# Second layer's experts: gate and up products with the weights stationary, and each tile's gate and up weights loaded from DRAM to a ring of eight

**Trace summary.** How to read it: one execution, slowest core, us unless ns; L and a number is a source line. 1 busy time by engine, 2 the same in 40 slices (tenths; PEclk the granted TensorE clock), 3 DMA queues, 4 the chain that set the end, 5 groups by cost and what they waited for, 6 DMA issues and landing times. The chain is left out here.

```text
span 783.2 us, 15890 instructions
## 1 busy us (share of the span) xinstructions
PE 655.6 (84%) x5159; PEld 506.3 (65%) x5159; DVE 529.1 (68%) x1116; ACT 482.3 (62%) x1180; POOL 329.9 (42%) x330
## 2 busy tenths in 40 slices
PE   4477887669999999997797988888888699799990
PEld 2355666458788887885675777776767456566660
DVE  8777898875779789976555677877878443133332
ACT  3456676557788878883554788777687534244440
POOL 4357877860306023300141545476485414423332
PEclk9858899869999999999999899999999999899995
DMA  4696555111999995203000111130210101111106
GB/s 128 141 246 152 115 114 106 21 57 47 228 168 173 174 166 89 55 1 93 1 0 1 50 51 45 51 104 19 82 41 12 39 22 49 52 37 37 40 23 162
DMA packets 121597, 62.52 MB, mean 80 GB/s; under 512 B 66083, under 2 KB 109990, under 8 KB 121393
## 3 DMA queue, kind: packets, MB, share of 16 engines
q1 hardware_dynamic: 95856, 45.71, 25.6%
q10 hardware_dynamic: 23392, 11.60, 9.8%
q0 software_dynamic: 2272, 4.24, 1.6%
HBM read 41.11 MB, written 19.83 MB: 78 GB/s over the span
## 5 line engine op out<-in xcount | busy, mean ns | idle before, releaser
L1023 DVE TENSOR_TENSOR b_in_lo<-b_inner,b_in_hi 128x512 fp32r<-128x512 f32 x128 | 99.1, 812 | 36.1 <-ACT b_in_hi L952 35.9
L964 ACT ACTIVATE b_inner<-b_up,b_b_now 128x512 f32<-128x512 f32 x128 | 87.4, 686 | 29.6 <-PE b_up L677 28.1
L1683 POOL TENSOR_TENSOR f_prob<-f_expd,f_rtotal 128x512 f32<-128x512 f32 x64 | 66.6, 1041 | 75.8 <-DVE f_rtotal L1894 73.3
L1826 ACT ACTIVATE f_expd<-f_s,f_negmax 128x128 f32<-128x128 f32 x256 | 90.6, 378 | 11.7 <-DVE f_negmax L1886 11.7
L557 POOL TENSOR_TENSOR a_prob<-a_expd,a_rtotal 128x1024 f32<-128x1024 f32 x32 | 76.0, 2374 | 35.4 <-DVE a_rtotal L489 19.9
L952 ACT ACTIVATE b_in_hi<-b_inner 128x512 fp32r<-128x512 f32 x128 | 79.8, 632 | 0.0
L2058 POOL DMA_INDIRECT expert_rows<-d_y,qk x39 | 38.0, 974 | 88.9 <-DVE d_y L2201 78.9
L2194 DVE TENSOR_TENSOR d_inner<-d_relu,d_u 128x512 f32<-128x512 f32 x39 | 26.8, 688 | 65.4 <-PE d_u L2086 64.0
L668 POOL TENSOR_TENSOR b_w_hi<-b_w,b_zeros 128x512 fp32r<-128x512 f32 x14 | 21.6, 1542 | 109.7 <-DMA b_w<-in_W_dram 64.1
L1734 PE MATMUL f_t<-ident,f_prob 128*128 128x128 f32 x256 | 42.5, 290 | 23.5 <-POOL f_prob L1683 22.6
L1826 ACT ACTIVATION_READ_ACCUMULATOR f_expd<-f_s,f_negmax 128x1 f32 x256 | 56.1, 219 | 0.0
(11 more groups left out here) (280 smaller groups left out, 1694.6 us busy)
## 6 DMA issues: line engine op xcount, KB each, us to landing
routed_rows<-b_empty ACTq DMA_DIRECT2D x1, 8385.0 KB, 94.8
b_gate_rows<-gate_rows SPq DMA_DIRECT2D x8, 1024.0 KB, 14.8
kn<-k_parts SPq DMA_DIRECT2D x16, 288.0 KB
qn<-q_parts SPq DMA_DIRECT2D x16, 288.0 KB
b_w<-in_W_dram SPq DMA_DIRECT2D x14, 256.0 KB, 16.2
qk<-routed_rows SPq DMA_DIRECT2D x39, 65.0 KB, 1.8
qk<-in_Wg_dram SPq DMA_DIRECT2D x8, 256.0 KB, 2.8
qk<-in_Wu_dram SPq DMA_DIRECT2D x8, 256.0 KB, 3.0
```

What stands on the lines that cost most here:

```text
L964: a.activation(inner[:, k % 2, c, :], up_ps[:, c, :], ACT.Gelu, bias=b1_now[:, b, c:c + 1]).then_inc(innered, 1)
L1023: v.tensor_tensor(in_lo[:, k % 2, c, :], inner[:, k % 2, c, :], in_hi[:, k % 2, c, :].bitcast(F32), ALU.subtract).then_inc(in_lo_done, 1)
L1683: g.tensor_tensor(prob[:, q % 2, :, :], expd[:, q, :, :], rtotal[:, q, :].unsqueeze(2).broadcast_to([P, HQ, T]), ALU.mult).then_inc(probed, 1)
L1826: ins = a.activation(expd[:, q, j, :], s_ps[:, q, j, :], ACT.Exp, bias=negmax[:, q, j:j + 1], accum_out=total[:, q, j:j + 1])
```

**Timings so far.**

- time, median of 3 (lowest to highest): 780.54 us (779.92 to 781.52)
- profiled execution: its time, its span: 785.01 us, 783.2 us
- TensorE (matmul) busy over the span: 655.6 us, 84%
- TensorE weight load busy: 506.3 us, 65%
- VectorE, ScalarE, GpSimd busy: 68%, 62%, 42%
- DMA, mean over the span: 80 GB/s
- largest lines of the chain that ended last: d_y_ps L2102 4%, d_u L2086 4%, d_g L2082 4%, d_innerT_ps L2094 2%

**Reference program.**

```python
x = x + L0_xattn(layernorm(x), ctx)
x = x + L0_ffn(layernorm(x))      # 8 experts, top 2, gelu, computed densely
x = x + L1_xattn(layernorm(x), ctx)
x = x + L1_ffn(x)

def L1_ffn(x):                    # T = 2048, D = 128, E = 8, K = 2, DFF = 512
    logits = einsum('td,ed->te', xt, Wr)
    scores = softmax(logits)
    k_scores, k_ids = top_k(scores, 2)
    k_w = k_scores / (k_scores.sum() + eps)
    combine = sum(one_hot(k_ids, E) * k_w[..., None], axis=1)
    g = einsum('td,efd->etf', xt, Wg)
    u = einsum('td,efd->etf', xt, Wu)
    h = relu(g) * u
    out_e = einsum('etf,edf->etd', h, Wd)
    return einsum('te,etd->td', combine, out_e)
```

**Patch.** In the second layer's experts:

- Gate and up are computed with a block of 128 columns of the weights as the stationary operand and the turned rows (128 columns) as the moving one, four such products each. They come out already turned, so the four turns of the product and ScalarE's copy of them are gone, and the pipeline is one step shorter.
- Gate and up weights no longer lie in SBUF for each expert. Each tile loads those of its expert, 128 x 1024 float32 (512 KB), into a slot of a ring of eight. SyncE issues the loads of tiles 0 and 1 at the end of the attention block, ScalarE the others, four tiles ahead, after reading the expert's place from the table. Only the down weights are loaded during the attention, in one transfer per expert.
- The last group's router turns stand one step later in TensorE's order.

In the first layer's experts the last of the router's logits and the turn of its weights stand later, and VectorE's part is split in two.

```diff
@@ first layer's experts, TensorE and VectorE
-                            for j in range(NG):
+                            for j in range(NG - 1):
                                 gate.tensor_logits(t, tr_ps[:, 0, :], xnT, ln.xnT_done, j)
+                        if first(e) and k == 1:
+                            gate.tensor_logits(t, tr_ps[:, 0, :], xnT, ln.xnT_done, NG - 1)
...
-                        if first(e) and k == 1:
+                        if first(e) and k == 2:
                             gate.tensor_turn(t, tr_ps[:, 1, :], ident[:])
...
+                            if first(e) and k == 1 and c == 1:
+                                gate_scores()
@@ end of the attention block, SyncE
                 for i in range(AHEAD):
                     load_tile(sp, keep, i)
+                    if i < 2:
+                        load_weights(sp, io, keep, i)
@@
+def load_weights(eng, io, keep, i):
+
+    at = eng.value_load(keep["route"].column_entry(i), min_val=0, max_val=(E - 1) * WIDE)
+    eng.dma_start(tile_weights(keep)[:, i % RING, :], io["Wgud"][:, bass.ds(at, 2 * FF)]).then_inc(keep["wgu_in"][i % RING], 16)
@@ load_expert
-    sp.dma_start(here[:, 0:FF], io["Wg"][e]).then_inc(done, 16)
-    sp.dma_start(here[:, FF:2 * FF], io["Wu"][e]).then_inc(done, 16)
-    sp.dma_start(here[:, 2 * FF:].rearrange("p (k d) -> p k d", k=KF),
-                 io["Wd"][e].rearrange("(k p) d -> p k d", p=P)).then_inc(done, 16)
+    sp.dma_start(here[:, 2 * FF:], io["Wgud"][:, e * WIDE + 2 * FF:e * WIDE + WIDE]).then_inc(done, 16)
@@ experts_layer1, TensorE
-                def up(i, at):
+                def up(i):
                     t.wait_ge(rowsT_done, i + 1)
+                    t.wait_ge(wgu_in[i % RING], 16 * (i // RING + 1))
                     if i >= 2:
                         t.wait_ge(relued, i - 1)
-                    t.matmul(g_ps[:, i % 2, :], rowsT[:, i % 2, :], wts[:, bass.ds(at, FF)],
-                             start=True, stop=True).then_inc(gated, 1)
+                    for c in range(KF):
+                        ins = t.matmul(g_ps[:, i % 2, c * T:c * T + T], wgu[:, i % RING, c * P:c * P + P], rowsT[:, i % 2, :],
+                                       start=True, stop=True, skip_group_check=True)
+                    ins.then_inc(gated, 1)
...
-                def turn_inner(i):
...
-                    for c in range(KF):
-                        ins = t.transpose(innerT_ps[:, c * T:c * T + T], inner[:, i % 2, c * P:c * P + P], ident[:])
-                    ins.then_inc(inner_turned, 1)
...
                     route_step(i, 0)
-                    if 0 <= i - 1 < TILES:
-                        turn_inner(i - 1)
-                    if i >= 2:
-                        down(i - 2, where[i - 2])
+                    if i:
+                        down(i - 1, where[i - 1])
                     route_step(i, 1)
@@ experts_layer1, ScalarE
+                def next_weights(i):
+                    wait_table(a, i)
+                    if i >= RING:
+                        a.wait_ge(upped, i - RING + 1)
+                    load_weights(a, io, keep, i)
...
+                next_weights(2)
                 copy_rows(0)
-                for i in range(TILES + 1):
+                next_weights(3)
+                for i in range(TILES):
                     if i + 1 < TILES:
                         copy_rows(i + 1)
-                    if i < TILES:
-                        rectify(i)
+                    rectify(i)
+                    if i + 4 < TILES:
+                        next_weights(i + 4)
                     route_step(i, 0)
-                    if i >= 1:
-                        copy_inner(i - 1)
                     route_step(i, 1)
```

More of the change, by code:

```diff
@@ L975, in body @@
                             rows.scalar(a, tr_ps, NG - 1)
+                        if first(e) and unit == 2 * KF - 1:
                             gate.scalar_exp(a)
-                        if first(e) and unit == 2 * KF + 1:
+                        if first(e) and unit == 3 * KF + 1:
                             gate.scalar_turned(a, tr_ps[:, 1, :])
@@ L993, in _, with gate_scores @@
                 ln.normalise(v, x, NG - 1)
-                def gate_weights():
+                def gate_scores():
                     v.wait_ge(small_in, 48)
@@ L1008, in gate_weights @@
                                                  gate.top[:, :, 1:2].broadcast_to([P, NB, E]), ALU.is_ge))
+                def gate_weights():
                     v.wait_ge(gate.exped, 1)
@@ L1954, in tile_rows, with tile_weights @@
     return flat[:, E * WIDE:E * WIDE + RING * ROW].rearrange("p (b c) -> p b c", b=RING)
+def tile_weights(keep):
+    flat = keep["qk"][:, 0, :, :, :].rearrange("p n c t -> p (n c t)")
+    return flat[:, 0:RING * WIDE].rearrange("p (b f) -> p b f", b=RING)[:, :, 0:2 * FF]
+def load_weights(eng, io, keep, i):
+    at = eng.value_load(keep["route"].column_entry(i), min_val=0, max_val=(E - 1) * WIDE)
+    eng.dma_start(tile_weights(keep)[:, i % RING, :], io["Wgud"][:, bass.ds(at, 2 * FF)]).then_inc(keep["wgu_in"][i % RING], 16)
 def load_tile(sp, keep, i):
@@ L1985, in experts_layer1 @@
         rows, rows_in = tile_rows(keep), keep["rows_in"]
+        wgu = tile_weights(keep)
         rowsT = sb("rowsT", [P, 2, T])
-        relu, inner = sb("relu", [P, 2, FF]), sb("inner", [P, 2, FF])
+        relu = sb("relu", [P, 2, FF])
         innerT = sb("innerT", [P, 2, KF, T])
@@ L1993, in experts_layer1 @@
         turn_ps = ctx.enter_context(nc.psum_tensor("d_turn", [P, GT], F32))
-        innerT_ps = ctx.enter_context(nc.psum_tensor("d_innerT_ps", [P, GT], F32))
         route_ps = ctx.enter_context(nc.psum_tensor("d_route_ps", [P, GT], F32))
@@ L1999, in experts_layer1 @@
         gated, upped, relued, innered = sem("gated"), sem("upped"), sem("relued"), sem("innered")
-        inner_turned, innerT_done, downed, y_done = sem("inner_turned"), sem("innerT_done"), sem("downed"), sem("y_done")
+        downed, y_done = sem("downed"), sem("y_done")
+        wgu_in = keep["wgu_in"]
         picked_in = [sem(f"picked_in{k}") for k in range(NG)]
@@ L2076, in turn_rows, with down @@
                     t.transpose(turn_ps[:, 0:T], rows[:, b, 0:D], ident[:]).then_inc(rows_turned, 1)
-                def up(i, at):
+                def up(i):
                     t.wait_ge(rowsT_done, i + 1)
+                    t.wait_ge(wgu_in[i % RING], 16 * (i // RING + 1))
                     if i >= 2:
                         t.wait_ge(relued, i - 1)
-                    t.matmul(g_ps[:, i % 2, :], rowsT[:, i % 2, :], wts[:, bass.ds(at, FF)],
-                             start=True, stop=True).then_inc(gated, 1)
+                    for c in range(KF):
+                        ins = t.matmul(g_ps[:, i % 2, c * T:c * T + T], wgu[:, i % RING, c * P:c * P + P], rowsT[:, i % 2, :],
+                                       start=True, stop=True, skip_group_check=True)
+                    ins.then_inc(gated, 1)
                     if i >= 2:
                         t.wait_ge(innered, i - 1)
-                    t.matmul(u_ps[:, i % 2, :], rowsT[:, i % 2, :], wts[:, bass.ds(at + FF, FF)],
-                             start=True, stop=True).then_inc(upped, 1)
-                def turn_inner(i):
-                    t.wait_ge(innered, i + 1)
-                    if i:
-                        t.wait_ge(innerT_done, i)
-                    for c in range(KF):
-                        ins = t.transpose(innerT_ps[:, c * T:c * T + T], inner[:, i % 2, c * P:c * P + P], ident[:])
-                    ins.then_inc(inner_turned, 1)
-                def down(i, at):
-                    t.wait_ge(innerT_done, i + 1)
+                    for c in range(KF):
+                        ins = t.matmul(u_ps[:, i % 2, c * T:c * T + T], wgu[:, i % RING, FF + c * P:FF + c * P + P], rowsT[:, i % 2, :],
+                                       start=True, stop=True, skip_group_check=True)
+                    ins.then_inc(upped, 1)
+                def down(i, at):
+                    t.wait_ge(innered, i + 1)
                     if i:
@@ L2106, in route_step @@
                 def route_step(i, late):
-                    if (i, late) == (0, 1):
+                    if (i, late) == (1, 0):
                         route.tensor_turn(t, route_ps, last, 0, GB)
-                    if (i, late) == (1, 0):
+                    if (i, late) == (1, 1):
                         t.wait_ge(route.xnT_done, last + 1)
@@ L2123, in _ @@
                 where = {}
-                t.wait_ge(keep["wts_in"], 16 * 3 * E)
+                t.wait_ge(keep["wts_in"], 16 * E)
                 turn_rows(0)
-                for i in range(TILES + 2):
+                for i in range(TILES + 1):
                     if i < TILES:
@@ L2131, in _ @@
                             turn_rows(i + 1)
-                        up(i, where[i])
+                        up(i)
                     route_step(i, 0)
```

(29 more changed lines are left out.)

**Outcome.** The edit saved 1.7% of the run time.

The kernel after the change takes 767.67 us, the median of four runs (764.05 to 771.28), against 780.23 us for the kernel before beside it. The ratio is 0.9833, with a 95% interval of 0.980 to 0.9865. That is 12.6 us less, where 763.5 us had been forecast. The profiled execution of the kernel after took 771.28 us (span 769.6 us), 13.6 us less span than the profiled one before. It is the longest of the four, as the profiled one before (785.01 us) is longer than each of the others, so the traces compare two long executions.

What follows compares the result with a forecast made beforehand. The stage of 39 tiles was taken as bound by TensorE, at 3.16 us per step. Savings of 5.4 + 9.3 + 2 = 16.7 us gave a forecast of 763.5 us, range 757 to 771.

Steps and rivals of the forecast that it cites:

- the stretch ahead of tile 15: First 15 tiles of the second layer: GpSimd's ten scatters begin earlier by 3.16 + 6 x 0.37 = 5.4 us, range 4 to 8.
- nothing to 1 us: First layer's experts: the moved router parts were counted as gaining nothing to 1 us.
- The step fell from 3.16 to 2.79 us: Steady tile step on TensorE: four turns out, about 0.43 us; gate and up 0.89 instead of 0.86 each; 2.79 us.
- 25 full steps: From tile 15's turn to the last down product: 25 steps, each 0.37 us shorter, give 9.3 us.
- about 2 for the pipeline: From tile 15's turn to the last down product: one step less in the pipeline gives about 2 us more.
- fits: ScalarE in the tiles: it loses a copy and gains a table read and an issue per tile, which fits.
- with longer landings: DMA in the tile stage: about 230 GB/s should go through, with longer landings; no time was given for them.
- The other side: 39 tiles: at 180 GB/s a tile's 640 KB take 3.55 us, tiles wait, about 790 us; chance of slower 0.05.

**Why the prediction was right, and where it was off.**

The forecast was 763.5 us in a range of 757 to 771; the kernel took 767.7 us, 12.6 us less than before. The direction and the main cause held. That the number came within 4.2 us is in part luck: the stretch ahead of tile 15 fell 6.2 us short of its forecast, and about 3 us came from the first layer, which had been counted as nothing to 1 us.

**The main cause.** The second layer's 39 tiles of 128 rows are bound by TensorE. With the weights stationary, gate and up come out already turned, so four turns per tile are gone and the pipeline is one step shorter. The step fell from 3.16 to 2.79 us, as forecast, and the stretch from tile 15's turn to the last down product from 84.5 to 72.5 us. The forecast had 9.3 us for 25 full steps and about 2 for the pipeline: 11.3, measured 12.0. The sum is closer than its terms. The traces have 22 full steps there, worth 8.1 us; tile 15's own step, at the low clock in both, fell from 6.4 to 5.0 us, and the end of the pipeline gave 2.5 us. With the old products put back and all else left as changed, the step was 3.16 us again and the kernel took 780.65 us, the time of before (ratio 1.0008, 0.9974 to 1.0041).

**Where it failed: the 15 tiles ahead of it.** Tile 15 can be loaded only when GpSimd's ten row scatters, which write the late tokens' rows to the table in DRAM, have landed. The forecast gave this part 5.4 us, by which those scatters would come earlier. Nothing was gained: from the attention's last output product to tile 15's turn took 59.8 us before and 60.6 after. With the new products and no streaming (all weights in place, the choice of the expert left out) it took 52.6 us, 7.2 less than before, 2.0 of them in tile 5's step, which ran at the low clock before. So the mechanism was there, at about its forecast size. Streaming the weights, which the forecast had priced at nothing, paid it away in three places:

- *The end of the attention block, 1.9 us.* SyncE issues two more transfers there, each with a read of the table, some 1.1 us apiece, and the next block waits for it. With two row loads moved out of that block, TensorE's idle time between the blocks fell from 2.7 to 0.8 us; the kernel took 765.1 us. The forecast looked at how much ScalarE had to do, and never at SyncE's order.
- *Tile 0 and the steps up to tile 5, 3.8 us.* ScalarE read the table and issued tile 2's weights ahead of its first copy (0.6 us), and TensorE ran gate and up of tile 0 at the low clock (1.6 us). With the two row loads moved and the copies put first, the stretch from tile 0's turn to the first late row scatter was 28.5 us, against 32.0 in the changed kernel and 28.2 without streaming; the median time was 762.4 us. The other 1.6 us are the low clock at tile 5. The kernel before has it there too, and TensorE waited as long ahead of that tile where the clock stayed high (1.91 against 1.92 us), so that part is not shown to be a cost of streaming. That ScalarE's added work "fits" was true of its load, and not of its order.
- *The last row scatter, 2.2 us.* The forecast had said "with longer landings" and gave them no price. That scatter is on the path to tile 15, and it took 4.65 us to land instead of 2.30, since two 512 KB loads were issued in the 3 us ahead of it. Held back, they let it land in 2.29 us, but then slowed the load of tile 15's rows from 1.77 to 3.92 us, and the time was 766.2 us, which can't be told from 767.7.

Of DMA transfers in different queues, the Trainium skill (page "DMA: Bandwidth & Descriptors", section "Queues, rings and completion order") says that each of the 16 engines takes turns between its queues, a packet at a time. By that rule a row scatter shares the engines with the weights in flight, and the trace agrees: 2.29 us without them, 4.65 with them.

**What the forecast counted as nothing to 1 us: the first layer's router.** In the traces, that layer's experts take 181.6 to 183.9 us with the new order and 185.7 to 186.3 with the old. TensorE had waited for the last logits (2.39 us in the trace before) and then ran products at the low clock; now it has other products to run. This is about 3 us, and makes up for about half of what streaming took back. In the time alone it isn't proven: with the router put back the kernel took 769.45 us, too near to 767.67 for the intervals.

**The risk that was named.** The other side was a DMA rate of 180 GB/s, with tiles waiting for weights. It did not come: the DMA engines moved 212 GB/s in the mean of the steady part, in slices of up to 323, and no steady step waited for weights. (At 180 GB/s the 640 KB of a tile would take 3.64 us and not 3.55; nothing hangs on it.)

**What to carry to other kernels.**

A stream that fits by bandwidth still costs where it meets a transfer that something waits for, and where its issues stand ahead of other work: price the extra issues of each queue at block ends and at a stage's start, and the landing of every transfer on the critical path beside the new traffic. A change that shortens a pipeline ahead of such a wait gains only if the wait itself stays as long as it was; read that wait by itself. Moving a competing transfer to another moment helps only if nothing on the path is in flight then.

**What the runs showed of the hardware that was not expected.**

- The clock fell after short waits, but not after each. With idle times of 0.80 and then 1.28 us ahead of the first tile, its gate and up pieces ran at 1.2 GHz (1.73 us from the start of gate to the start of up; granted clock 0.55 over the two); with 0.79 and then 0.69 us, at 2.4 GHz (0.96 us, granted clock 1.00), with weight loads in flight in both. Ahead of tile 5, waits of 1.91 and 1.92 us in two kernels left the clock high in one and low in the other (1.00 and 0.64). It doesn't follow the DMA traffic: it was high at 333 GB/s and low at 42. The Trainium skill (page "TensorE: Matmul & The Clock Gate", section "What's actually happening") says that the slow clock is the default and activity releases it; the traces agree in that the clock, low after the waits, came back while TensorE worked on without one.
- With the weights' 4 KB rows in flight the core moved 212 GB/s in the mean of 65 us and up to 323 in slices of 1.6 us, while the landing of a result scatter went from 2.2 to 4.6 us in the median. With eight slots of rows and results this delayed nothing in the steady part.
- The attention, which the compared kernels share apart from their weight loads, took 194.4 to 199.6 us from its first score product to its last output group in the changed kernel and its variants. Differences of a few us in one execution's span therefore mean little, and the stretches above are the better measure.
